# Masked maximum in one VectorE instruction a head, and a new order of transposes, row loads and last loads, in a two-layer transformer on one core

## The chip, the cores and the metric

The kernel runs on one core of a Trainium2 chip, in one launch. The metric is the device time of the whole execution in microseconds. Three runs of the kernel before took 1271.88, 1277.51 and 1279.24 us (median 1277.51). The profile was taken in an execution of its own of 1271.81 us.

## The reference

`x` is (4, 512, 512) in fp32: four batches of 512 tokens with 512 channels. Two pre-norm layers follow each other, each with an attention and a feed-forward part and a residual sum behind each:

```
x = x + attn0(layernorm(x))    # 32 heads of 16, softmax over all 512 keys, biases
x = x + ffn0(layernorm(x))     # one 512x512 matmul with dequantized weights, bias
x = x + attn1(layernorm(x))    # rotary q and k, causal mask, 32 heads of 16
x = x + ffn1(layernorm(x))     # three 512x512 matmuls with +-1 weights, relu between
```

The softmax needs the maximum of each row of scores (query by key). In the second layer the scores above the diagonal are masked first (-1e30).

## The kernel before

**Steps, quads and slots.** The attention is cut into 256 steps, 128 a layer. Four steps are a quad: four heads of one batch, all 512 queries and keys; there are 64 quads (v = 0 to 63). Every engine walks the same list of slots in program order, `slot(s)`, one attention step each; the engines meet only at semaphores.

**What one quad passes through.** SP loads the query and key rows of the quad from DRAM (`load_rows`, L612) into one of three buffers. Six slots ahead of its exponentials, PE makes the plain scores (`score_pair`, L1211, tile `s`), two pairs of heads a step, and VectorE takes their row maxima (`pair_max`): in the first layer one reduction of a pair (L898), in the second first the mask of the diagonal block, added in place (L896), and behind a semaphore the reduction. `max_split` (L906, L908) splits the maxima in two parts, PE transposes them (`max_transpose`, L1256, four small matmuls into a score bank), ScalarE copies them out (`copy_max`, L1078), and SP writes them as two more rows beside the query rows (`place_max`, L619). Only then can PE make the transposed, already shifted scores (`shifted_tile`, L1229, tile `st`, two banks). ScalarE exponentiates them (L1096, L1103), in the second layer GpSimd clears the masked corner (L838), and PE multiplies with the values and a column of ones (`weigh`, L1246, tile `o`). The sums go through DRAM to VectorE's reciprocal (L1045) and back to DRAM (`store_recs`, L646); the unnormalized output goes to `att_dram`.

**Dense work.** Everything else (projections, normalization transposes, feed-forward) is a list of units that a planner spreads over the slots (`CHUNKS`), one unit of 12 matmuls a slot in the first layer, about 8 matmuls a slot in the second. They run at the end of PE's slot; in slots 0 to 122 they share one bank (`d`), so a unit waits until VectorE has evacuated the one before. Where a slot has little dense work, PE runs `filler` matmuls (L1277) whose result nobody reads.

**The order around the change.** In slots with s % 4 == 2 PE transposes the maxima of the next quad. Before the change it does so behind the fillers and, where the slot's first dense unit isn't a normalization transpose, behind the first 3 of that unit's 12 matmuls. It waits there for the split maxima and for VectorE's first reduction of the slot. In the same slots VectorE does that reduction ahead of the evacuation (`early`).

SP issues all DMAs, in one program order. `load_rows(v)` stands first in slot 4(v-2); it waits for the last shifted tile of quad v-3 (end of PE's slot 4(v-2)-1) and issues four DMAs. Within a slot follow: attended loads (`load_attended`: values L596, reciprocals L597), x loads (L575), sums (L638), stores of Q/K parts (L655, L658, L665), x stores (L580), `store_recs`, `store_attended`, `place_max`.

**The tail.** The last batch's attended values are loaded by group of queries (`by_group`). The last group's load waits for the last quad's reciprocals in DRAM; VectorE multiplies (L1019), ScalarE and VectorE split (L1143, L1013), and the last quarter of each of the four O units' matmuls needs them. Then follow normalization, two hidden layers and the output, with fillers between.

Of the kernel before, what the change touches and what calls it, by code (L numbers as in the profile page):

```python
# [12 lines left out]
P = 128  # L13
# [32 lines left out]
SGN_MUL, SGN_ADD = 2 * P, 2 * P + KT  # L46
POWER = 2 * P + 2 * KT
# [5 lines left out]
def table_of_constants():  # L53
# [8 lines left out]
    c[:, MASK:MASK + P] = np.where(r[None, :] > r[:, None], NEG, 0.0)  # L62
# [142 lines left out]
def fillers():  # L205
# [8 lines left out]
    fill.update(zip(range(LAST + 11, LAST + 16), (8, 7, 7, 3, 6)))  # L214
    kept = {}
# [7 lines left out]
def sums_slots(v):  # L223


    if v == QUADS - 1:
        return 5, 6, 7
    return (7, 8, 9) if v == QUADS - 9 or v > QUADS - 4 else (7, 10, 11)
# [36 lines left out]
PIECES += [("sign", n, k, UNITS[FIND[PLACE[1, B - 1, 0], "V", QT - 1]].end + 1 + KT * n + k)  # L265
# [5 lines left out]
def x_slot(u):  # L271

    if u.kind == "T" and u.layer == 0 and not STAGES[u.stage][3]:
        return u.slot - 5
    if u.kind == "O":
        return STAGES[-1][4] + 3 if u.stage == len(STAGES) - 1 else u.slot - (1 if u.layer else 6)
# [28 lines left out]

LOADED_AT, TIMES_AT, SPLIT_AT = defaultdict(list), defaultdict(list), defaultdict(list)
# [77 lines left out]
def build(nc, io, out):  # L384
# [9 lines left out]
    with ExitStack() as ctx:  # L394
# [9 lines left out]
        const = sb("const", [P, KEPT])  # L404
# [22 lines left out]
        zeros = sb("zeros", [P, QT, QH])  # L427
# [7 lines left out]
        s_in = sb("s_in", [P, 3])  # L435
        s2x = sb("s2x", [P, 3])
# [7 lines left out]
        minus_set, minus_in, v_set, mask_added = sem("minus_set"), sem("minus_in"), sem("v_set"), sem("mask_added")  # L444
# [121 lines left out]
        with nc.Block() as block:  # L566

            @block.sync
            def _(sp):
# [12 lines left out]
                def load_attended(u):  # L582
                    m, q = order_of("O", u.idx), quads_until(u.layer, u.b) - (6 - 2 * u.n if by_group(u) else 0)
                    sp.wait_ge(vals_out, 16 * q)
                    sp.wait_ge(recs_out, 16 * q)
# [110 lines left out]
                def slot(s):  # L696
                    if s > 0 and s % QT == 0 and s // QT + 2 < QUADS:
# [723 lines left out]
```

## Time and profile before

| | |
|---|---|
| median of 3 runs | 1277.51 us |
| profiled execution | 1271.81 us |
| its span (first to last instruction) | 1270.0 us |
| mean granted TensorE clock | 0.991 |
| PE / DVE / ACT / POOL busy | 1196.8 / 943.6 / 657.0 / 413.9 us |

The 1.8 us between the profiled execution and its span lie outside the instructions. PE is TensorE, PEld its weight load, DVE VectorE, ACT ScalarE, POOL GpSimd, SP the engine that issues DMAs (SPq its DMA issues). Times in rows are microseconds, means in nanoseconds. `L898` is line 898 of the kernel before. The granted clock is 1.00 at 2.4 GHz and 0.50 at 1.2 GHz. The end of a matmul is modelled, so a matmul of 512 columns is listed with some 0.4 us while the next one starts 0.23 us behind it.

### The profile page before, as it was taken

How to read it: one execution, taken by the hardware profiler on the slowest of the kernel's cores; microseconds unless marked ns; L12 is line 12 of the kernel's file. 1: busy time of each engine (PE TensorE's matmuls, PEld its weight loads, DVE VectorE, ACT ScalarE, POOL GpSimd, SP SyncE). 2: the span in 40 equal slices, each digit the busy share in tenths (PEclk: the TensorE clock that was granted, in tenths of full speed). 3: DMA queues.
4: the chain of work that ended last, by engine and by line, in shares of the span. 5: the costliest groups of instructions: out<-in, count | busy, mean ns of one | idle time of the engine just before them, and what ended most of it. 6: DMA issues, size and time to landing. Idle time of an engine off the chain costs nothing.

```text
span 1270.0 us, 20200 instructions
## 1 busy us (share of the span) xinstructions
PE 1196.8 (94%) x6929; PEld 667.5 (53%) x6929; DVE 943.6 (74%) x1476; ACT 657.0 (52%) x1273; POOL 413.9 (33%) x586
## 2 busy tenths in 40 slices
PE   6999999999999989999999998999999998989978
PEld 4645555554444535455445554555545565555546
DVE  5775866767886768877688987998879688777443
ACT  3165655655664555644565444544444645645513
POOL 1142532104330143301431335453355443432410
PEclk9999999999999999999999999999999999989989
DMA  6756556476533653336633466344674363353220
GB/s 209 233 146 185 160 175 186 115 226 179 127 94 86 171 167 91 94 85 179 185 74 86 120 186 202 78 120 128 177 205 100 81 179 73 84 162 70 78 84 34
DMA packets 136592, 171.92 MB, mean 135 GB/s; under 512 B 31124, under 2 KB 61460, under 8 KB 136492
## 3 DMA queue, kind: packets, MB, share of 16 engines
q1 hardware_dynamic: 136492, 170.64, 48.5%
q8 instruction: 56, 0.92, 0.3%
q14 instruction: 44, 0.36, 0.1%
HBM read 92.94 MB, written 76.55 MB: 133 GB/s over the span
## 4 chain that ended last, share of the span: by engine, by line
PE 70%; DVE 11%; DMA 6%; issue 5%; ACT 3%; SPq 3%; POOL 1%; DVEq 0%; ACTq 0%
PE st L1229 13%; PE o L1246 11%; PE d L77 8%; PE d L78 6%; PE d L79 6%; PE s L1211 6%; DVE row_max L898 3%; PE s L77 2%; PE s L1256 2%; ACT probs L1103 2%; PE s L78 2%; PE s L79 2%; DMA k_rows<-qk_parts 2%; DMA tmp<-recs_dram 2%; PE s L1330 1%
## 5 line engine op out<-in xcount | busy, mean ns | idle before, releaser
L898 DVE TENSOR_REDUCE row_max<-s 128x2 f32<-128x1024 f32 (+3 forms) x512 | 516.5, 1018 | 64.0 <-PE s L1211 54.5
L1103 ACT ACTIVATE probs<-st 128x512 f32<-128x512 f32 (+1 forms) x768 | 404.6, 581 | 305.7 <-PE st L1229 304.8
L1229 PE MATMUL st<-q_rows,k_rows 50*128 50x512 f32 (+3 forms) x1024 | 324.1, 415 | 13.8 <-DMA q_rows<-max_rows 8.1
L1211 PE MATMUL s<-k_rows,q_rows 48*128 48x512 f32 (+3 forms) x1024 | 294.3, 402 | 10.1 <-DMA k_rows<-qk_parts 7.0
L1229 PEld LDWEIGHTS st<-q_rows,k_rows 50*128 50x128 f32 x1024 | 145.0, 185 | 253.1 <-ACT probs L1103 167.0
L1246 PE MATMUL o<-probs,v_all 128*17 128x512 f32 (+3 forms) x2048 | 228.9, 519 | 0.8 <-POOL probs L838 0.7
L896 DVE TENSOR_TENSOR s<-s,const 128x256 f32<-128x256 f32 x256 | 108.6, 424 | 66.8 <-PE s L1211 66.4
L1211 PEld LDWEIGHTS s<-k_rows,q_rows 48*128 48x128 f32 x1024 | 137.2, 186 | 18.2 <-DMA k_rows<-qk_parts 8.1
L77 PE MATMUL d<-w_hi,xT_hi 128*128 128x512 f32 x216 | 93.3, 432 | 12.0 <-DVE xT_lo L1013 7.5
L837 POOL TENSOR_TENSOR gate<-zeros 128x1 f32<-128x1 f32 x128 | 25.3, 197 | 222.3 <-ACT probs L1103 151.0
L77 PE MATMUL d<-xT_hi,w_hi 128*128 128x512 f32 x200 | 86.1, 431 | 8.3 <-DVE tmp L959 2.8
L1096 ACT ACTIVATE probs<-st 128x256 f32<-128x256 f32 (+1 forms) x128 | 57.8, 485 | 61.9 <-issue 44.6
L78 PE MATMUL d<-w_lo,xT_hi 128*128 128x512 f32 x216 | 85.8, 397 | 0.0
L79 PE MATMUL d<-w_hi,xT_lo 128*128 128x512 f32 x216 | 85.3, 395 | 0.0
L786 POOL TENSOR_TENSOR stage_lo<-tmp,stage_hi 128x512 fp32r<-128x512 f32 x32 | 40.4, 1282 | 135.9 <-ACT stage_hi L1136 135.9
L838 POOL TENSOR_SCALAR_AFFINE_SELECT probs<-probs 128x512 f32<-128x512 f32 x128 | 81.8, 639 | 0.0
L760 POOL TENSOR_SCALAR var_eps<-mean_var 128x1 f32<-128x1 f32 x64 | 18.0, 281 | 192.9 <-DVE mean_var L923 192.7
L78 PE MATMUL d<-xT_lo,w_hi 128*128 128x512 f32 x200 | 79.3, 396 | 0.0
L79 PE MATMUL d<-xT_hi,w_lo 128*128 128x512 f32 x200 | 79.0, 395 | 0.0
L1246 PEld LDWEIGHTS o<-probs,v_all 128*17 128x17 f32 x2048 | 34.0, 95 | 71.5 <-issue 69.0
L1078 ACT ACTIVATE max_rows<-s 8x512 fp32r<-8x512 f32 x64 | 37.4, 585 | 62.5 <-PE s L1256 62.3
L801 POOL TENSOR_TENSOR xa<-xa,bias 128x512 f32<-128x512 f32 x32 | 42.4, 1330 | 77.2 <-DMA xa<-in_L_attn_x 58.2
(172 smaller groups left out, 1742.6 us busy)
## 6 DMA issues: line engine op xcount, KB each, us to landing
q_rows<-qk_parts SPq DMA_DIRECT2D x128, 192.0 KB, 3.7
k_rows<-qk_parts SPq DMA_DIRECT2D x128, 192.0 KB, 4.5
qk_parts<-stage_hi SPq DMA_DIRECT2D x32, 512.0 KB, 2.8
qk_parts<-stage_lo SPq DMA_DIRECT2D x64, 256.0 KB, 3.5
att_dram<-o_rows SPq DMA_DIRECT2D x64, 256.0 KB, 3.3
qk_parts<-stage_hi SPq DMA_DIRECT2D x64, 256.0 KB, 3.6
xa<-in_L_attn_x SPq DMA_DIRECT2D x32, 256.0 KB, 4.5
tmp<-att_dram SPq DMA_DIRECT2D x31, 256.0 KB
```

The source lines that it names most:

```text
L77: pe.matmul(out, lhs_hi, rhs_hi, start=first, stop=False)
L78: pe.matmul(out, lhs_hi, rhs_lo, start=False, stop=False)
L79: return pe.matmul(out, lhs_lo, rhs_hi, start=False, stop=last)
L801: pool.tensor_tensor(xa[:, u.n, :], xa[:, u.n, :], bias[:, n, :], ALU.add).then_inc(signal, 1)
L838: pool.affine_select(diagonal, diagonal, [[0, QH], [1, P]], ALU.is_ge, 0.0, base=0, channel_multiplier=-1).then_inc(masked, 1)
L896: dve.tensor_tensor(diagonal, diagonal, masked_by, ALU.add).then_inc(mask_added, 1)
L898: dve.reduce_max(row_max[:, v % 2, qt, heads], scores(layer, i)[:, :, 0:n], AX_X)\
L1096: act.activation(probs[:, i % 2, pair:QH:2, q0:T], both[:, :, 0:T - q0], ACT.Exp, scale=SCALE)\
L1103: act.activation(probs[:, i % 2, h, q0:T], st_bank[h % 2][:, q0:T], ACT.Exp, scale=SCALE)\
L1211: mm = pe.matmul(scores(layer, i)[:, place, 0:n], q_rows[at:at + QK_ROWS, v % 3, pair, qt * P:(qt + 1) * P], k_rows[at:at + QK_ROWS, v % 3 ...
L1229: pe.matmul(st_bank[h % 2][:, into], k_rows[at:at + MAX_ROWS, v % 3, h // 2, k * P:(k + 1) * P], q_rows[at:at + MAX_ROWS, v % 3, h // 2, q ...
L1246: mm = pe.matmul(o_bank[32 * h:32 * h + HD + 1, q0:T], v_all[:, gb % 3, k, 8 * g + QH * quad + h, :], probs[:, i % 2, h, q0:T], start=k == ...
```

## The change

1. Second layer: mask and maximum are one `tensor_tensor_reduce` a head (two a pair) in place of one addition and one reduction a pair. It adds a bf16 mask over the whole width of the scores, writes them back and gives the maximum. The mask in the table of constants grows from 128 to 256 fp32 columns; the block of zeros for `max_split` is now a part of it, and GpSimd's memset of it is gone.
2. PE transposes the maxima ahead of fillers and dense work in slots before slot 122, and ahead of the fillers in later slots without dense work.
3. `load_rows(v)` moves from the head of slot 4(v-2) to slot 4(v-3)+3, behind that slot's loads and sums and ahead of its stores of parts. Most `store_recs` move two slots later, from 4v+11 to 4v+13.
4. Tail: the last group's values are loaded two slots ahead of its reciprocals, three of the four last x loads four slots ahead of them, the fourth one slot behind; 12 fillers stand ahead of the matmuls that need the last group.
5. GpSimd's pieces of the +-1 weights come three slots later.

The parts left out of the diff are the layout of the constants, the semaphore counts that follow from it, and declarations.

```diff
--- before.py
+++ after.py
...
@@ -212,6 +215,7 @@
         if passes < 6:
             fill[s] = (2 if passes == 0 else 0) if s < CAUSAL else int(6 - passes)
     fill.update(zip(range(LAST + 11, LAST + 16), (8, 7, 7, 3, 6)))
+    fill[LAST + 8] = 12
     kept = {}
     for s, n in fill.items():
         u = next(u for u in starts if u.slot >= s)
@@ -225,7 +229,9 @@

     if v == QUADS - 1:
         return 5, 6, 7
-    return (7, 8, 9) if v == QUADS - 9 or v > QUADS - 4 else (7, 10, 11)
+    if v == QUADS - 9 or v > QUADS - 4:
+        return 7, 8, 9
+    return 7, 10, 11 if v + 1 in (QUADS - 9, QUADS - 3) else 13


 SUMS_AT, RECS_AT, RECS_OUT_AT = ({4 * v + sums_slots(v)[i]: v for v in range(QUADS)} for i in range(3))
@@ -262,7 +268,7 @@
 PIECES = ([("ow", 0, k, 3 + 2 * k) for k in range(KT)] + [("ffn", 1, k, 12 + 4 * k) for k in range(KT)]
           + [("qkv", n, k, 43 + KT * n + k if n < 2 else 53 + 2 * k) for n in range(3) for k in range(KT)])
 PIECES += [("wo", 0, k, UNITS[FIND[PLACE[0, B - 1, 1], "F", QT - 1]].end + 1 + 2 * k) for k in range(KT)]
-PIECES += [("sign", n, k, UNITS[FIND[PLACE[1, B - 1, 0], "V", QT - 1]].end + 1 + KT * n + k)
+PIECES += [("sign", n, k, UNITS[FIND[PLACE[1, B - 1, 0], "V", QT - 1]].end + 4 + KT * n + k)
            for n in range(3) for k in range(KT)]
 assert all(p[3] < q[3] for p, q in zip(PIECES, PIECES[1:]))
 PIECE_AT = {slot: i for i, (_, _, _, slot) in enumerate(PIECES)}
@@ -273,7 +279,9 @@
     if u.kind == "T" and u.layer == 0 and not STAGES[u.stage][3]:
         return u.slot - 5
     if u.kind == "O":
-        return STAGES[-1][4] + 3 if u.stage == len(STAGES) - 1 else u.slot - (1 if u.layer else 6)
+        if u.stage == len(STAGES) - 1:
+            return LAST - 1 if u.n < QT - 1 else LAST + 4
+        return u.slot - (1 if u.layer else 6)


 X_AT = defaultdict(list)
...
@@ -579,23 +587,27 @@
                     dst = out if u.layer else x1_dram
                     sp.dma_start(dst[u.b, u.n * P:(u.n + 1) * P, :], xa[:, u.n, :]).then_inc(x_out[u.n], 16)

-                def load_attended(u):
+                def load_values(u):
+
                     m, q = order_of("O", u.idx), quads_until(u.layer, u.b) - (6 - 2 * u.n if by_group(u) else 0)
                     sp.wait_ge(vals_out, 16 * q)
-                    sp.wait_ge(recs_out, 16 * q)
                     if by_group(u) and u.n == 2:
                         sp.wait_ge(pieces, pieces_until("sign"))
                         sp.wait_ge(at_ready, m - 1)
                     else:
                         wait(sp, at_low, m - 1)
                     wait(sp, turned, pairs_until(u.stage))
-                    vals, recs_of = ((att_by_group[:, 0:HD, u.n, :], rec_by_group[:, u.n, :]) if by_group(u) else
-                                     (att_dram[u.layer, u.b, :, 0:HD, u.n, :, :].rearrange("h d g t -> h d (g t)"),
-                                      rec_dram[u.layer, u.b, :, u.n, :, :].rearrange("h g t -> h (g t)")))
-                    vals_to, recs_to = attended_tiles(u)
-                    sp.dma_start(vals_to, vals).then_inc(at_in[m % 2], 16)
-                    sp.dma_start(recs_to, recs_of.unsqueeze(1).to_broadcast([8, HD, T]))\
-                      .then_inc(at_in[m % 2], 16)
+                    vals = (att_by_group[:, 0:HD, u.n, :] if by_group(u) else
+                            att_dram[u.layer, u.b, :, 0:HD, u.n, :, :].rearrange("h d g t -> h d (g t)"))
+                    sp.dma_start(attended_tiles(u)[0], vals).then_inc(at_in[m % 2], 16)
+
+                def load_recs(u):
+
+                    m, q = order_of("O", u.idx), quads_until(u.layer, u.b) - (6 - 2 * u.n if by_group(u) else 0)
+                    sp.wait_ge(recs_out, 16 * q)
+                    of = (rec_by_group[:, u.n, :] if by_group(u) else
+                          rec_dram[u.layer, u.b, :, u.n, :, :].rearrange("h g t -> h (g t)"))
+                    sp.dma_start(attended_tiles(u)[1], of.unsqueeze(1).to_broadcast([8, HD, T])).then_inc(at_in[m % 2], 16)

                 def load_rows(v):
                     layer, b, g, quad, _ = of_step(QT * v)
@@ -694,10 +706,14 @@
                     sp.dma_start(probs[:, n % 2, :, :], w0[:, :, n * C:(n + 1) * C]).then_inc(w0_in[n % 2], 16)

                 def slot(s):
-                    if s > 0 and s % QT == 0 and s // QT + 2 < QUADS:
-                        load_rows(s // QT + 2)
                     for u in LOADED_AT[s]:
-                        load_attended(u)
+                        if u.idx != LAST_GROUP:
+                            load_values(u)
+                            load_recs(u)
+                    if s == LAST + 1:
+                        load_values(UNITS[LAST_GROUP])
+                    if s == LAST + 3:
+                        load_recs(UNITS[LAST_GROUP])
                     for u in X_AT[s]:
                         load_x(u)
                     if s == FIRST - 2:
@@ -725,6 +741,8 @@
                             sp.dma_start(s_in[:, n:n + 1], io[f"L1_ffn_s{n}"].to_broadcast([P, 1])).then_inc(bias_in, 16)
                     if s in SUMS_AT:
                         spread_sums(SUMS_AT[s])
+                    if s > 0 and s % QT == 3 and s // QT + 3 < QUADS:
+                        load_rows(s // QT + 3)
                     for u in DONE_AT[s - 1]:
                         if u.kind in "QK" and u.layer == 0:
                             store_parts(u)
...
@@ -891,17 +908,22 @@
                         wait(dve, parts_ready, v - 1)
                     dve.wait_ge(s_tile, 4 * j + 2 * i + 2)
                     if layer:
-                        diagonal = scores(layer, i)[:, :, n - P:n]
-                        masked_by = const[:, MASK:MASK + P].unsqueeze(1).to_broadcast([P, 2, P])
-                        dve.tensor_tensor(diagonal, diagonal, masked_by, ALU.add).then_inc(mask_added, 1)
-                        dve.wait_ge(mask_added, 2 * (j - STEPS // 2) + i + 1)
-                    dve.reduce_max(row_max[:, v % 2, qt, heads], scores(layer, i)[:, :, 0:n], AX_X)\
-                       .then_inc(s_max, 1)
+                        mask = const[:, MASK:MASK + T // 2].bitcast(BF16)
+                        for place in range(2):
+                            head = range(QH)[heads][place]
+                            s_of = scores(layer, i)[:, place, 0:n]
+                            masked_max = dve.tensor_tensor_reduce(s_of, s_of, mask[:, T - n:T], 1.0, NEG, ALU.add,
+                                                                  ALU.max, row_max[:, v % 2, qt, head:head + 1])
+                        masked_max.then_inc(s_max, 1)
+                    else:
+                        dve.reduce_max(row_max[:, v % 2, qt, heads], scores(layer, i)[:, :, 0:n], AX_X).then_inc(s_max, 1)

                 def max_split(v):
                     maxima = row_max[:, v % 2, :, :].rearrange("p q (u o) -> p q o u", o=2)
                     nothing = zeros[:, :, :].rearrange("p q (u o) -> p q o u", o=2)
                     dve.wait_ge(s_max, 8 * (v + 1))
+                    if v == 0:
+                        dve.wait_ge(const_in, 16)
                     wait(dve, maxT_done, v)
                     dve.tensor_tensor(max_parts[:, :, :, 0, :], maxima, nothing, ALU.add).then_inc(part_step, 1)
                     dve.wait_ge(part_step, v + 1)
...
@@ -1365,10 +1387,14 @@
                         score_pair(j, 1)
                     if 0 <= s < STEPS and not together:
                         shifted_tile(s, 3)
+
+
+                    turn = s % QT == 2 and 0 <= s + 2 < STEPS
+                    if turn and (s < CAUSAL or not CHUNKS[s]):
+                        max_transpose((s + 2) // QT)
+                        turn = False
                     if s in FILL_AT:
                         filler(*FILL_AT[s])
-
-                    turn = s % QT == 2 and 0 <= s + 2 < STEPS
                     for idx, begin, end in CHUNKS[s]:
                         if turn and UNITS[idx].kind != "T":
                             dense(UNITS[idx], begin, begin + 1)
@@ -1378,8 +1404,6 @@
                             turn = False
                         if begin < end:
                             dense(UNITS[idx], begin, end)
-                    if turn:
-                        max_transpose((s + 2) // QT)

                 pe.wait_ge(const_in, 16)
                 for s in range(FIRST, END + 1):
```

## Rows read from the trace of the kernel before

**Rows 1.** Busy time by stretch: start:end, length, engines busy, granted clock, DMA share, GB/s.
```profile
690.00:1000.00 310.00, 297.00 (x1912) 169.90 (x1910) 266.80 (x489) 150.08 (x315) 134.41 (x235) 0.99 0.53 140
...
sum 1270.00, PE 1196.81 PEld 667.47 DVE 943.59 ACT 657.05 POOL 413.89; mean PE 149.60 PEld 83.43 DVE 117.95 ACT 82.13 POOL 51.74
```

**Rows 2.** The chain that ended last, by engine (page, part 4).
```profile
PE 70%; DVE 11%; DMA 6%; issue 5%; ACT 3%; SPq 3%; POOL 1%; DVEq 0%; ACTq 0%
```

**Rows 3.** Waits of PE: who waited for whom, us in total, times, longest.
```profile
PE st L1229 <- DMA q_rows<-max_rows: 8.1, 4, 3.4
...
PE s L1211 <- DMA k_rows<-qk_parts: 7.0, 4, 3.4
```

**Rows 4.** Timeline of two first-layer slots: start, length, instruction, [idle before <- releaser].
```profile
165.66 1.23 DVE L898 TENSOR_REDUCE row_max<-s 128x2 f32<-128x1024 f32 x1 [1.49 <-PE s L1211]
...
167.60 0.51 PE L77 MATMUL d<-w_hi,xT_hi 128*128 128x512 f32 x1 [0.39 <-DVE stage_lo L948]
...
168.41 0.60 PE L1256 MATMUL s<-const,max_parts 128*8 128x128 f32 x4
...
384.36 0.50 PE L77 MATMUL d<-xT_hi,w_hi 128*128 128x512 f32 x1 [0.93 <-DVE tmp L959]
```

**Rows 5.** Timeline around 460 us: SP's issues (SPq) and PE's wait for rows.
```profile
455.57 2.83 SPq L665 DMA_DIRECT2D qk_parts<-stage_lo  x1
...
459.81 0.53 SPq L612 DMA_DIRECT2D q_rows<-qk_parts  x1
...
466.49 0.50 PE L1211 MATMUL s<-k_rows,q_rows 48*128 48x512 f32 x2 [3.39 <-DMA k_rows<-qk_parts]
```

**Rows 6.** Timeline around 775 us, second layer.
```profile
774.34 0.72 PE L1211 MATMUL s<-k_rows,q_rows 48*128 48x128 f32 x4 [1.02 <-DMA k_rows<-qk_parts]
...
775.69 0.24 DVE L1045 RECIPROCAL recs<-sums 128x16 f32<-128x16 f32 x1
775.76 1.47 PE L1277 MATMUL s<-const 128*128 128x512 bf16 x6
...
777.07 0.60 PE L1256 MATMUL s<-const,max_parts 128*8 128x128 f32 x4
...
783.36 0.50 PE L1229 MATMUL st<-q_rows,k_rows 50*128 50x512 f32 x1 [2.14 <-DMA q_rows<-max_rows]
```

**Rows 7.** Timeline at 1128 us, and busy time of the stretch behind it.
```profile
1128.16 0.79 PE L1229 MATMUL st<-q_rows,k_rows 50*128 50x512 f32 x1 [3.39 <-DMA q_rows<-max_rows]
...
1128.00:1133.00 5.00, 4.84 (x21) 3.00 (x22) 3.14 (x6) 2.70 (x5) 1.60 (x4) 0.50 1.03 231
```

**Rows 8.** Timeline of the last attended load, and busy time of two stretches there.
```profile
1220.02 0.62 SPq L596 DMA_DIRECT2D tmp<-att_dram  x1
...
1220.69 0.60 SPq L597 DMA_DIRECT2D tmp<-recs_dram  x1
...
1221.39 1.83 SPq L575 DMA_DIRECT2D xa<-x_dram  x4
1226.65 0.69 DVE L1019 TENSOR_TENSOR tmp<-tmp 128x512 f32<-128x512 f32 x1 [8.65 <-DMA tmp<-recs_dram]
...
1228.79 0.79 PE L77 MATMUL d<-w_hi,xT_hi 128*128 128x512 f32 x1 [7.52 <-DVE xT_lo L1013]
...
1221.00:1228.80 7.80, 0.28 (x3) 0.01 (x1) 1.39 (x2) 0.63 (x1) 0.00 (x0) 0.80 0.66 202
1228.80:1233.00 4.20, 4.20 (x11) 2.99 (x12) 2.42 (x5) 0.00 (x0) 0.72 (x2) 0.55 0.00 0
```

**Rows 9.** VectorE groups by shape: busy us, mean ns | idle before, releaser.
```profile
L898 DVE TENSOR_REDUCE row_max<-s 128x2 f32<-128x1024 f32 x320 | 383.8, 1215 | 57.4 <-PE s L1211 54.5
...
L896 DVE TENSOR_TENSOR s<-s,const 128x256 f32<-128x256 f32 x256 | 108.6, 424 | 66.8 <-PE s L1211 66.4
...
L984 DVE TENSOR_TENSOR xa<-d,xa 128x512 f32<-128x512 f32 x29 | 19.9, 686 | 15.2 <-PE d L79 15.2
...
L923 DVE BATCH_NORM_AGGREGATE mean_var<-stats 128x2 f32<-128x6 f32 x64 | 11.6, 182 | 2.2
```

More of the change, by code:

```diff
@@ L45 @@
 MASK = P
-SGN_MUL, SGN_ADD = 2 * P, 2 * P + KT
-POWER = 2 * P + 2 * KT
+SGN_MUL, SGN_ADD = P + T // 2, P + T // 2 + KT
+POWER = P + T // 2 + 2 * KT
 KEPT = POWER + 1
@@ L61, in table_of_constants @@
     c[:, POWER] = -0.5
-    c[:, MASK:MASK + P] = np.where(r[None, :] > r[:, None], NEG, 0.0)
+    mask = np.zeros((P, T), np.float32)
+    mask[:, T - P:] = np.where(r[None, :] > r[:, None], NEG, 0.0)
+    c[:, MASK:MASK + T // 2] = (mask.view(np.uint32) >> 16).astype(np.uint16).view(np.float32)
     pos = np.arange(T, dtype=np.float32)
@@ L303, in attended_at @@
     return times - (2 if u.n < 2 else 1), times, u.slot - 1
+LAST_GROUP = FIND[len(STAGES) - 1, "O", QT - 1]
 LOADED_AT, TIMES_AT, SPLIT_AT = defaultdict(list), defaultdict(list), defaultdict(list)
@@ L402, in bank @@
             return ctx.enter_context(nc.psum_tensor(name, [P, 512], F32))
-        const = sb("const", [P, KEPT])
+        const = sb("const", [P, KEPT + 6])
         w_hi = sb("w_hi", [P, 3, KT, C], F32R)
@@ L426, in build @@
         max_parts = sb("max_parts", [P, QT, 2, PARTS, QH // 2], F32R)
-        zeros = sb("zeros", [P, QT, QH])
+        zeros = const[:, MASK:MASK + QT * QH].rearrange("p (q h) -> p q h", q=QT)
         gate = sb("gate", [P, 2])
@@ L434, in build @@
         recs = sb("recs", [P, 2, 16])
-        s_in = sb("s_in", [P, 3])
-        s2x = sb("s2x", [P, 3])
+        s_in, s2x = const[:, KEPT:KEPT + 3], const[:, KEPT + 3:KEPT + 6]
         s_banks = ctx.enter_context(nc.psum_tensor("s", [P, 4, 512], F32))
@@ L443, in build @@
         const_in, bias_in, angles_in, vb_in = sem("const_in"), sem("bias_in"), sem("angles_in"), sem("vb_in")
-        minus_set, minus_in, v_set, mask_added = sem("minus_set"), sem("minus_in"), sem("v_set"), sem("mask_added")
+        minus_set, minus_in, v_set = sem("minus_set"), sem("minus_in"), sem("v_set")
         w0_in = [sem(f"w0_in{n}") for n in range(2)]
@@ L747, in slot @@
                         load_piece(PIECE_AT[s + 2])
-                sp.dma_start(const[:, :], io["consts"][:, 0:KEPT]).then_inc(const_in, 16)
+                sp.dma_start(const[:, 0:KEPT], io["consts"][:, 0:KEPT]).then_inc(const_in, 16)
                 for s in range(FIRST - 5, END + 1):
@@ L875, in _ @@
                 pool.memset(o_rows[0:PARTS, :], -1.0).then_inc(minus_set, 1)
-                pool.memset(zeros[:, :, :], 0.0).then_inc(v_set, 1)
                 for n in range(3):
                     pool.memset(v_all[:, n, :, :, HD:HD + 1], 1.0).then_inc(v_set, 1)
-                pool.wait_ge(v_set, 4)
+                pool.wait_ge(v_set, 3)
                 pool.wait_ge(const_in, 16)
@@ L968, in evacuate @@
                         if u.idx < len(START0):
-                            dve.wait_ge(v_set, 4)
+                            dve.wait_ge(v_set, 3)
                         vals = src[:, :].rearrange("p (h d) -> p h d", h=HEADS)
```

## The prediction

> **What bounds the kernel now.** I read the stretches first. PE is busy for 1196.8 of 1270 us; in 690 to 1000 us it is busy for 297 of 310 us while VectorE has 266.8 [rows 1]. The chain that ended last says the same: 70% PE, 11% VectorE, 6% DMA, 5% gaps without a cause [rows 2]. So the time is PE's program order plus its 73 us of idle time, and VectorE's work in the second layer is mostly cover, not bound. Third, PE's waits: two releasers have something to do with the moved DMAs, the placed maxima (8.1 us in 4 waits) and the key rows (7.0 us in 4) [rows 3]. Last, the timeline at each of these places and at the tail, where PE stands for 7.52 us in one piece [rows 8]. An edit is worth what it takes off one of these idle pieces, and what the clock loses behind them: after the stall at 1128 us PE works a whole 5.00 us stretch at granted 0.50, the 1.2 GHz level [rows 7].
>
> **Transposes ahead of dense work, first layer.** Rows 4 show the pattern of a slot with s % 4 == 2: VectorE's early reduction ends at 165.66 + 1.23 = 166.89, and only then does it evacuate the dense bank; PE is ready at 167.21, waits 0.39 us for that evacuation, does 3 matmuls, then the transposes at 168.41. In the new order the transposes come at 167.21: what they wait for ended at 166.89, so they start at once and fill the 0.39 us. The four last some 0.45 us (0.60 with a modelled end, less the overlap of about 0.15) [rows 4]. The timeline has 18 such slots. In 11 the stall is 0.32 to 0.40 us: 11 x 0.36 = 4.0 us. In five it is 0.92 to 1.36 us (one stands as 0.93 at 384.36) and the transposes cover 0.45 of it: 2.2 us. In two a row stall comes just before and VectorE is behind; there I count nothing. Gain 6.2 us.
> Against it: three slots (-2, 78, 110) have fillers and no dense unit. There the fillers cover a wait for VectorE that now shows first, and run afterwards. Two fillers last 0.49 us (six last 1.47 [rows 6]); three such slots cost at most 3 x 0.49 = 1.5 us, and at least nothing. I take 1.4, near the upper end, since these transposes start right behind the reduction that they wait for. Net gain 4.8 us.
>
> **Rows sooner.** At 455.57 SP stands 2.83 us in a store of parts that waits for GpSimd's low part, and only at 459.81 issues the query rows; the keys land 3.39 us too late for PE at 466.49 [rows 5]. In the new order the row loads stand ahead of those stores. The shifted tile that they wait for is done by then (before 454), so they go out near 455.6, 4.2 us sooner: the stall of 3.39 goes. Behind it is what the stall cost in clock: 3.4 us at half rate in place of full, 1.7, by the same pattern as in rows 7. A second stall of 1.75 us (at 622.87, the same stores ahead of the rows) goes too. The other two of the four are 1.02 [rows 6] and 0.87 us. There no store of parts stands ahead, only the `store_recs` issue of 0.6 us, so I take 0.7 + 0.7. Sum 3.4 + 1.7 + 1.75 + 1.4 = 8.2 us.
> What is queued behind the rows' wait now: stores of parts and of x in the slot, which go some 2 us later (four issues of 0.5 us). Parts have at least two units until their buffer is reused, and x stores several slots. I count nothing, and 2 us at worst.
>
> **Fillers behind the transposes, second layer.** At 775.76 six fillers last 1.47 us and the transposes start at 777.07, though the reduction they need ended near 775.77. The maxima then come 2.14 us late for PE at 783.36 [rows 6]. A twin lies at 935 to 945 us with 1.75 us. Transposes 1.2 us sooner take 1.2 from each, and with less than 1 us of idle time left the low clock behind each (about 3.4 us at half rate, 1.7 each) may not come. That is 2 x 1.2 + 2 x 1.7 = 5.8 us at best; if the writes of the maxima queue behind other loads all the same it is nothing. I take 4. The stall of 3.39 us at 1128.16 [rows 7] has dense work in its slot, so the order there stays and I leave it.
>
> **Tail.** Today SP issues values at 1220.02, reciprocals at 1220.69 and four x loads (1 MB) at 1221.39; VectorE starts at 1226.65 and PE at 1228.79 [rows 8]. Values, reciprocals and x share the DMA engines at 202 GB/s [rows 8]. In the new order values and three x loads are done before. The reciprocals go out at 1220.1 and land alone: 0.6 of issue, 256 KB at 202 GB/s = 1.3 us, and 1.3 us until the first bytes move, as now (1221.0 with 27 GB/s) gives about 1223.4, 3.1 us sooner. PE then starts near 1225.7. Twelve fillers (2.9 us) end at 1224.2, so they delay nothing, and the idle time is 1.5 us rather than 7.5. Then the stretch 1228.80 to 1233.00, granted 0.55, runs at full clock: 4.2 x 0.45 = 1.9 us. Gain 5.0; lower bound 2 (x alone out of the way), upper 6.
>
> **Mask and maximum in one.** A full-width pair costs 0.424 + 1.215 = 1.64 us now; the nearest row for one pass of 512 elements from PSUM with a second input is 0.686, so two heads cost 1.37 [rows 9]. The trace has no instruction with this accumulator. Bounds: 1.37 if the maximum is free; 2 x (0.686 + 0.608) = 2.59 if each head is passed a second time at the rate of the reduction. I take 1.5, near the pass itself. On 256 pairs that frees 20 to 50 us of VectorE, but PE sees it only where it waits for an evacuation behind an early reduction, some eight waits of 0.7 to 1.2 us in the second layer, 0.2 each: gain 1.5 us.
> The Trainium skill, "VectorE: DVE Perf Modes", section "Two Vector instructions with no wait between them", says that an operation that also writes out its accumulator is two instructions, the second an accumulator read. By that rule with the shortest VectorE row of this trace (0.182 [rows 9]) for the read the pair would take 1.74, no less than now, and this term of the sum would be 0 rather than 1.5. No run so far shows the read.
>
> **Other costs.** `store_recs` two slots later: the next reciprocal waits for it. Normally there is a slot between, but at 775.69 [rows 6] SP is a slot behind with parts and attended loads, and VectorE would stand 2 to 4 us there. Three such places, half hidden: 1.5 us (0 to 8). The constants grow by 64 KB, 0.3 us at 202 GB/s, ahead of x. The weight pieces move within slack of many slots: 0, since the unit that needs them comes more than 20 slots later.
>
> **Sum** against the profiled execution: 1271.8 - 4.8 - 8.2 - 4.0 - 5.0 - 1.5 + 1.5 + 0.3 = 1250.1 us, a gain of 21.7. The median before lies 5.7 us above its profiled execution, so on the scale of the medians 1277.5 - 21.7 = 1255.8; I say 1256. Its own range: unknowns of +-4 (maxima), +6.5 (reciprocals), 3 (tail) give 1246 to 1267.
>
> **Rivals.**
> *The stalls move instead of going.* The DMA engines are the queue, not SP: rows issued 4 us sooner land among attended loads, and the maxima wait behind them. For it: the write of the maxima before 1128.16 had nothing but loads in front of it. Against: the store that SP stood in at 455.57 is a wait, not a transfer. Then only the transposes and the tail remain, 4.8 + 3 = 8: 1269.7.
> *Late reciprocals.* `store_recs` and parts behind the rows hold VectorE in every quad with projections (some 24), 0.6 us each on PE beyond what is counted: 14 of 21.7 us gone, 1270, or at 1 us each 1279, no change.
> *VectorE becomes the bound, slower.* In 690 to 1000 us it is idle for 43 us over about 155 pairs, 0.28 a pair [rows 1]. If the new pair costs over 1.64 + 0.28 = 1.92 us, VectorE decides the second layer's pace, and each further 0.1 costs 25.6 us over 256 pairs. At 2.05 (a read of 0.34 a head) it is 33 us, less the other gains of 20: 1290. The accumulator read of the skill's page would be its mechanism. Against: the shortest operations here take 0.18.
> *It doesn't do what it says:* the rows' wait for the last shifted tile ends no sooner than now, so rows gain only where SP was behind. That is in the terms already.
>
> **Chances.** Forecast 0.62; stalls move 0.18; late reciprocals 0.10; VectorE bound 0.10. About 0.5% (6.4 us) is what a measurement of this kernel can tell from no change. Faster by more: all but a small part of the first, 0.60, two thirds of the second, 0.12, and 0.04 of the third: 0.76. Same: 0.13. Slower: the fourth and a rest, 0.11. The range 1244 to 1273 leaves out the slower case and a little on either side.
>
> **What would show it.** The first-layer slots with s % 4 == 2 shorter by 0.36, with no idle time ahead of L77; no wait of PE for key rows near 466 and 622; the maxima's wait at 783 and 944 under 1 us, and no stretch at granted 0.50 behind; PE's idle piece ahead of the last group's matmuls down from 7.5 to 1.5 us and full clock behind it; a masked maximum a head under 0.85 us. I am wrong if PE's waits on VectorE in the second layer grow, if reciprocals show idle time behind the store of the one before, or if the maxima come as late as now.

## The result, and the profile after

The changed kernel takes 1267.46 us (median of 12 runs, 1263.43 to 1269.18), the kernel before beside it 1274.65 us (12 runs). The ratio is 0.9932 with a 95% interval of 0.9914 to 0.9949: faster by 0.7%, which is 7.2 us by the medians and 8.7 us by the ratio, where 21.7 us were forecast. The execution with the profile took 1264.68 us, 7.1 less than that of before.

The first view is the busy time by stretch of the changed kernel, in the columns of [rows 1]. The first line is the same stretch of the second layer; the next two lie around 773 and 935 us.

```profile
690.00:1000.00 310.00, 291.86 (x1872) 166.21 (x1864) 228.35 (x784) 148.22 (x310) 133.48 (x231) 0.97 0.51 138
773.00:780.00 7.00, 6.68 (x32) 3.58 (x32) 3.75 (x17) 1.48 (x4) 0.00 (x0) 0.61 0.55 140
935.00:945.00 10.00, 7.65 (x36) 4.48 (x37) 5.44 (x20) 1.79 (x4) 0.69 (x2) 0.64 0.46 111
```

The page's first part gives each engine over the whole span:

```profile
PE 1198.5 (95%) x6941; PEld 668.1 (53%) x6941; DVE 886.9 (70%) x1988; ACT 655.5 (52%) x1273; POOL 412.7 (33%) x585
```

VectorE's work fell from 943.6 to 886.9 us over the span, and from 266.8 to 228.4 in the stretch, yet PE is busy there for 291.9 us, 5.1 less than in [rows 1], and the mean granted clock is 0.97, not 0.99. The loss sits in two places, where the granted clock means 0.61 and 0.64; it was 1.00 in both of these stretches of the kernel before. There PE ran in part at its 1.2 GHz level.

```profile
773.00:780.00 7.00, 5.58 (x44) 2.74 (x44) 6.21 (x10) 3.35 (x7) 5.01 (x7) 1.00 0.96 330
935.00:945.00 10.00, 7.58 (x51) 4.25 (x51) 7.06 (x12) 2.83 (x7) 5.57 (x9) 1.00 0.85 284
```

PE's waits, same columns as [rows 3] (changed kernel):

```profile
PE s L1233 <- DVE row_max L915: 13.6, 3, 6.9
PE s L1278 <- DVE row_max L919: 6.8, 10, 1.9
PE st L1251 <- DMA q_rows<-max_rows: 4.0, 2, 3.4
PE d L80 <- DVE xT_lo L1035: 3.9, 1, 3.9
PE s L1233 <- DMA k_rows<-qk_parts: 2.0, 4, 0.7
```

Set beside [rows 3] and [rows 8]: the waits for key rows fell from 7.0 to 2.0 us, those for the placed maxima from 8.1 to 4.0, the idle piece of the tail from 7.5 to 3.9. That is 12.7 us. Against it stands a line that had 0.4 us before: 13.6 us in three waits of the plain scores for a masked maximum. Who held VectorE is in its own waits, in the same view:

```profile
DVE recs L1067 <- DMA recs_dram<-recs: 31.4, 9, 8.1
```

And this is the first of the two places in the timeline (start, length, instruction, [idle before <- releaser]), where [rows 6] had its twin:

```profile
764.85 0.76 SPq L658 DMA_DIRECT2D recs_dram<-recs  x1
...
766.34 1.45 SPq L631 DMA_DIRECT2D q_rows<-max_rows  x2
...
771.62 0.25 DVE L1067 RECIPROCAL recs<-sums 128x16 f32<-128x16 f32 x1 [6.89 <-DMA recs_dram<-recs]
771.79 0.67 DVE L915 CUSTOM_DVE_ANT_0 s<-s,const 128x512 f32<-128x512 f32 x1
772.38 0.14 DVE L915 DVE_READ_ACCUMULATOR2_ANT row_max<- 128x1 f32 x1
...
773.03 0.14 DVE L915 DVE_READ_ACCUMULATOR2_ANT row_max<- 128x1 f32 x1
...
773.23 0.69 PE L1233 MATMUL s<-k_rows,q_rows 48*128 48x384 f32 x2 [5.74 <-DVE row_max L915]
```

SP issues the reciprocals' store of one quad at 764.85, behind parts and attended loads. The next quad's reciprocal waits for that store; it comes first in VectorE's program order, and the maxima behind it free the score banks. So, as the chain reads, PE stands for 5.74 us because a small store has not landed. At 937.24 the same chain gives 6.92 us. In [rows 6] the reciprocal at 775.69 had no wait.

### The profile page after: what moved, and what is told of

It is laid out like the page before. It is cut to its first block, busy times and chain, and to the rows that moved or that the text cites. A ratio compares the mean times of both kernels' runs of the same rounds, so it can differ in the third digit from the quotient of the medians.

```text
span 1262.4 us, 20708 instructions
## 1 busy us (share of the span) xinstructions
PE 1198.5 (95%) x6941; PEld 668.1 (53%) x6941; DVE 886.9 (70%) x1988; ACT 655.5 (52%) x1273; POOL 412.7 (33%) x585
## 4 chain that ended last, share of the span: by engine, by line
PE 76%; DVE 7%; DMA 5%; issue 3%; SPq 3%; ACT 3%; POOL 1%; DVEq 0%; ACTq 0%
PE st L1251 14%; PE o L1268 12%; PE d L80 8%; PE d L81 7%; PE d L82 7%; PE s L1233 7%; PE s L80 3%; DVE row_max L919 2%; PE s L1278 2%; PE s L81 2%; PE s L82 2%; DMA recs_dram<-recs 2%; ACT probs L1125 2%; PE d L1299 2%; PE d L1310 2%
## 5 line engine op out<-in xcount | busy, mean ns | idle before, releaser
L919 DVE TENSOR_REDUCE row_max<-s 128x2 f32<-128x1024 f32 x256 | 305.2, 1212 | 51.5 <-PE s L1233 50.8
L915 DVE CUSTOM_DVE_ANT_0 s<-s,const 128x128 f32<-128x128 f32 (+3 forms) x512 | 239.8, 514 | 108.4 <-PE s L1233 107.7
L1233 PE MATMUL s<-k_rows,q_rows 48*128 48x512 f32 (+3 forms) x1024 | 295.4, 402 | 16.1 <-DVE row_max L915 13.6
L855 POOL TENSOR_TENSOR gate<-const 128x1 f32<-128x1 f32 x128 | 25.7, 201 | 236.6 <-ACT probs L1125 166.2
L915 DVE DVE_READ_ACCUMULATOR2_ANT row_max<- 128x1 f32 x512 | 72.3, 141 | 0.0
```

The lines of the kernel that those rows point to most:

```text
L915: masked_max = dve.tensor_tensor_reduce(s_of, s_of, mask[:, T - n:T], 1.0, NEG, ALU.add, ALU.max, row_max[:, v % 2, qt, head:head + 1])
L919: dve.reduce_max(row_max[:, v % 2, qt, heads], scores(layer, i)[:, :, 0:n], AX_X).then_inc(s_max, 1)
L1233: mm = pe.matmul(scores(layer, i)[:, place, 0:n], q_rows[at:at + QK_ROWS, v % 3, pair, qt * P:(qt + 1) * P], k_rows[at:at + QK_ROWS, v % 3 ...
```

## The experiments

Ratios are to the kernel before, run on the same chip beside each group. "After" is the changed kernel. Lines such as L1067 shift by a few between kernels.

### Is it the late store of reciprocals?

My theory after the result: `store_recs`, moved from 11 to 13 slots behind its quad, costs the missing time. The rival: the rows, now issued ahead of parts and stores, delay everything behind them (the forecast's "stalls move"). Four kernels tell them apart.

**a_recs11**: after, the store at its old slot.

```diff
-    return 7, 10, 11 if v + 1 in (QUADS - 9, QUADS - 3) else 13
+    return 7, 10, 11
```

> The changed kernel with the stores of the reciprocals back in slot 4v+11, now behind the row loads of that slot. Theory 'late reciprocals' (in the changed kernel VectorE's reciprocal stands 6.89 and 8.09 us for the previous store near 772 and 936 us, PE then 5.74 and 6.92 us for a row maximum, and both places have low clock behind them): both stalls and the stretches at granted 0.50 behind them go, 12 to 16 us under the changed kernel, so 1.6 to 1.9% under the kernel before (ratio 0.981 to 0.984). Rival 'moved rows' (the row loads in their new place fill the DMA queue at these two places, and whatever store is in flight is late): the stall stays or goes to the maxima's write, ratio 0.990 to 0.995.

Measured: 1256.82 us (1256.38 to 1258.39), ratio 0.9862 (0.9839 to 0.9885). One number back in its place brings 10.6 us over after by the medians, and 8.9 us by the two ratios; this version beats both kernels. The gain is less than the 12 to 16 us expected. Its waits (us in total, times, longest):

```profile
PE st L1251 <- DMA q_rows<-max_rows: 9.2, 3, 3.5
DVE recs L1067 <- DMA recs_dram<-recs: 7.3, 3, 2.9
```

The reciprocals' wait shrank from 31.4 to 7.3 us and PE's 13.6 us behind it are gone. But the placed maxima rose from 4.0 to 9.2, and the key rows from 2.0 to 3.4. The spans agree with that balance: 13.6 - 5.2 - 1.4 = 7.0 us less idle time, 1262.4 - 1254.6 = 7.8 us less span. A likely reading is that the stalls in after gave late maxima time to land, and so hid part of them; it rests on one trace of each kernel.

**a_two_sems**: after, every DMA where it is; only what the reciprocal waits for is cut to its own buffer (and the loads of reciprocals wait for both counts).

```diff
-                        wait(dve, recs_out, 16 * v)
+                        wait(dve, recs_out[v % 2], 16 * (v // 2))
```

> The changed kernel with the order of its DMAs untouched, but two semaphores for the stores of reciprocals, one for each of the two buffers: VectorE then waits only for the store that last read the buffer it writes (two quads back), which has landed long before. Theory 'late reciprocals': as good as the run that stores in slot 4v+11, ratio 0.981 to 0.984, and no idle time of VectorE ahead of a reciprocal near 772 and 936 us. If the ratio stays at 0.990 to 0.995 the wait was a symptom, and the DMA queue ('moved rows') is the cause.

Measured: 1257.94 us, ratio 0.9866 (0.9841 to 0.9890), no different from a_recs11, and so also short of the ratio expected. VectorE's wait for the store is gone from the profile; PE's for the maxima is the larger of the two versions:

```profile
PE st L1252 <- DMA q_rows<-max_rows: 12.4, 4, 4.0
```

So the place of the store costs nothing measurable by itself. `recs` has two buffers, quad v overwrites what quad v-2 stored, but the single count asked for quad v-1's store too. It was this needless wait that the move made long.

**a_rows_back**: after, with only the row loads at the head of slot 4(v-2) again.

```diff
+                    if s > 0 and s % QT == 0 and s // QT + 2 < QUADS:
+                        load_rows(s // QT + 2)
...
-                    if s > 0 and s % QT == 3 and s // QT + 3 < QUADS:
-                        load_rows(s // QT + 3)
```

> The changed kernel with only the row loads back at the head of slot 4(v-2); the stores of reciprocals stay in slot 4v+13. Theory 'late reciprocals': the waits of VectorE for the stores stay (over 20 us in total), and the waits of PE for key rows near 466 and 622 us (3.39 and 1.75 us before) come back: 5 to 9 us over the changed kernel, ratio 0.998 to 1.001. Rival 'moved rows': the two stalls of 5.74 and 6.92 us go, and the time is no worse than that of the changed kernel, ratio 0.985 to 0.993.

Measured: 1270.04 us, ratio 0.9955 (0.9934 to 0.9975), 2.6 us above after, where 5 to 9 were expected; the two intervals overlap. Its waits:

```profile
DVE recs L1067 <- DMA recs_dram<-recs: 25.3, 10, 7.9
PE s L1233 <- DVE row_max L915: 12.5, 3, 6.8
PE s L1233 <- DMA k_rows<-qk_parts: 6.9, 4, 2.7
```

The stall of VectorE stays without the early rows, and the waits for keys are back at 6.9. The rival falls: the early rows don't cause the stall. What they are worth is less than expected.

**b_recs13**: the kernel before, with only the store moved two slots later.

```diff
-    return (7, 8, 9) if v == QUADS - 9 or v > QUADS - 4 else (7, 10, 11)
+    if v == QUADS - 9 or v > QUADS - 4:
+        return 7, 8, 9
+    return 7, 10, 11 if v + 1 in (QUADS - 9, QUADS - 3) else 13
```

> The kernel before with nothing but the stores of reciprocals two slots later (4v+13). Theory 'late reciprocals': this edit alone costs 8 to 15 us, ratio 1.006 to 1.012, with VectorE idle for 6 us or more ahead of a reciprocal at the two stage boundaries of the second layer (near 780 and 940 us). Rival 'moved rows': no difference, ratio 0.998 to 1.002.

Measured: 1285.65 us, ratio 1.0083 (1.0058 to 1.0109): 10.6 us slower from this edit alone. The timeline of b_recs13 shows the reciprocal and PE's wait of [rows 6]'s place:

```profile
777.74 0.67 SPq L648 DMA_DIRECT2D recs_dram<-recs  x1
...
780.70 1.45 SPq L621 DMA_DIRECT2D q_rows<-max_rows  x2
...
785.69 0.25 DVE L1047 RECIPROCAL recs<-sums 128x16 f32<-128x16 f32 x1 [7.53 <-DMA recs_dram<-recs]
...
787.58 0.69 PE L1213 MATMUL s<-k_rows,q_rows 48*128 48x384 f32 x2 [6.29 <-DVE row_max L900]
```

The reciprocal that waits for the store starts 8 us after the store's issue begins. Two ways of taking the wait out of after (-10.6 and -9.5 us by the medians, -8.9 and -8.4 by the ratios) and one of putting it into before (+10.6 us) give the same price within their intervals of 2 to 3 us to either side.

### What is each other part worth alone?

Each of these is the kernel before with one part of the change, and the store of reciprocals in its old slot.

**b_transposes**: only the order on PE.

```diff
+                    turn = s % QT == 2 and 0 <= s + 2 < STEPS
+                    if turn and (s < CAUSAL or not CHUNKS[s]):
+                        max_transpose((s + 2) // QT)
+                        turn = False
                     if s in FILL_AT:
                         filler(*FILL_AT[s])
```

> The kernel before with nothing but the new place of the transposes. As I worked it out: 6.2 us off in first-layer slots with s % 4 == 2, up to 1.4 back in three slots with fillers, and up to 5.8 off at 783 and 944 us where the transposes now stand ahead of fillers. In the changed kernel's trace the first slot cost more than I counted (a wait of 1.94 us and 3.4 us at granted 0.50 behind it), so I now expect 4 to 7 us, ratio 0.9945 to 0.997, and the maxima's waits at 783 and 944 us no shorter. Rival, that those waits do fall by 1.2 us each: 8 to 10 us, ratio 0.992 to 0.994.

Measured: 1272.80 us, ratio 0.9966 (0.9943 to 0.9989), 4.3 us (8.8 forecast for both layers). Its traced execution was the longest of the twelve, 1280.33 us. The place of [rows 6] in its timeline:

```profile
775.31 1.45 SPq L619 DMA_DIRECT2D q_rows<-max_rows  x2
...
781.77 0.49 PE L1229 MATMUL st<-q_rows,k_rows 50*128 50x512 f32 x1 [1.57 <-DMA q_rows<-max_rows]
```

The maxima are issued sooner, and PE still waits 1.57 us (2.14 before); the twin grew from 1.75 to 2.30 us. From the issue of the 8 KB writes to PE's use pass 6.5 us here (775.31 to 781.77), and 5.0 in the kernel before (778.31 to 783.36):

```profile
778.31 1.44 SPq L619 DMA_DIRECT2D q_rows<-max_rows  x2
```

What the earlier issue gained, the longer transfer took back. In the first layer the order does gain: from the transposes of slot -2 to those of slot 110 pass 544.7 us here (56.49 to 601.21) and 550.3 in the kernel before (57.48 to 607.77), 5.6 less.

**b_masked**: only mask and maximum in one, with the constants that belong to it.

```diff
-                        dve.tensor_tensor(diagonal, diagonal, masked_by, ALU.add).then_inc(mask_added, 1)
-                        dve.wait_ge(mask_added, 2 * (j - STEPS // 2) + i + 1)
...
+                            masked_max = dve.tensor_tensor_reduce(s_of, s_of, mask[:, T - n:T], 1.0, NEG, ALU.add,
+                                                                  ALU.max, row_max[:, v % 2, qt, head:head + 1])
```

> The kernel before with nothing but mask and maximum in one instruction a head. VectorE's busy time should fall by some 60 us (943.6 to 886.9 us in the changed kernel), and the time by 1 to 3 us, ratio 0.9975 to 0.9995, since PE was not waiting for VectorE in the second layer. Rival 'VectorE was the pace of the second layer': 8 us or more, ratio under 0.994.

Measured: 1271.83 us, ratio 0.9959 (0.9938 to 0.9981): 5.3 us, more than the 1 to 3 expected and the 1.5 of the forecast, though the interval reaches down to 2.4. PE's largest waits on VectorE between 690 and 1200 us, before:

```profile
PE s L1277 <- DVE xa L984: 2.5, 3, 1.1
PE s L1330 <- DVE xT_lo L942: 2.2, 3, 1.2
PE s L77 <- DVE xa L984: 1.6, 2, 1.0
```

and in b_masked:

```profile
PE s L1283 <- DVE xa L990: 1.9, 2, 1.0
PE s L1336 <- DVE xT_lo L948: 1.3, 2, 0.9
...
PE s L80 <- DVE xa L990: 0.2, 1, 0.2
```

6.3 us became 3.4 over these lines, and 9.6 became 5.4 over all of PE's waits for VectorE in that stretch: the evacuations behind early reductions come sooner, as the term had it, but by 4.2 us. The gain lies in the second layer: from the transposes of slot 122 to those of slot 250 pass 529.1 us before (663.55 to 1192.67) and 524.0 in b_masked (667.30 to 1191.33), 5.1 less.

**b_tail**: only the last group's loads apart and ahead, and twelve fillers.

```diff
         if u.stage == len(STAGES) - 1:
+            return LAST - 1 if u.n < QT - 1 else LAST + 4
...
+                    if s == LAST + 1:
+                        load_values(UNITS[LAST_GROUP])
+                    if s == LAST + 3:
+                        load_recs(UNITS[LAST_GROUP])
```

> The kernel before with nothing but the last group's loads, the x loads and the 12 fillers of the tail. Predicted 5.0 us off; the changed kernel's trace has the piece from the last copy of the outputs to PE's last quarter only 1.0 us shorter (15.85 to 14.87), since the last store of reciprocals lands 0.7 us later behind the values and the load takes 4.5 us where I took 3.4. So 1 to 3 us now, ratio 0.998 to 0.9992; rival, the predicted 5 us: 0.996.

Measured: 1275.99 us, ratio 0.9998 (0.9976 to 1.0020): nothing that can be measured, though the interval leaves room for up to 3 us. Its timeline, as [rows 8]:

```profile
1217.18 0.60 ACT L1100 ACTIVATE o_rows<-o 128x512 f32<-128x512 f32 x1 [1.62 <-PE o L1260]
...
1225.56 0.59 SPq L606 DMA_DIRECT2D tmp<-recs_dram  x1
1225.58 2.54 PE L1291 MATMUL st<-const 128*128 128x512 bf16 x11
...
1230.09 0.69 DVE L1033 TENSOR_TENSOR tmp<-tmp 128x512 f32<-128x512 f32 x1 [7.08 <-DMA tmp<-recs_dram]
...
1232.23 0.80 PE L77 MATMUL d<-w_hi,xT_hi 128*128 128x512 f32 x1 [4.11 <-DVE xT_lo L1027]
```

The idle piece is 4.11 us in place of 7.52 mainly because fillers stand in it. From the last copy of outputs (1217.18) to PE's last quarter pass 15.05 us; in the kernel before they were 15.85 (1212.94 to 1228.79), 0.8 more:

```profile
1212.94 0.60 ACT L1086 ACTIVATE o_rows<-o 128x512 f32<-128x512 f32 x1 [1.62 <-PE o L1246]
```

One trace of before flatters the old tail, though. The other four traced kernels with the old order need 16.26 us there (b_masked), 18.09 (b_recs13), 18.15 (b_rows) and 18.44 (b_transposes), while the eight with the new order lie between 14.33 and 15.05. So the chain lost 0.8 to 3.4 us, 2.6 between the two means, and b_tail's interval can't tell that from nothing.

**b_rows**: only the row loads moved (the diff of a_rows_back the other way).

> The kernel before with nothing but the row loads moved ahead; the stores of reciprocals stay in slot 4v+11. Predicted: 8.2 us off, 5.1 + 1.4 of it by the wait at 466 us with its clock and 1.75 at 622 us: ratio 0.993 to 0.996. Rival 'the stalls move': the maxima's waits at 783 and 944 us grow by what the key rows lose, and the ratio is 0.997 to 1.0.

Measured: 1272.92 us, ratio 0.9975 (0.9951 to 1.0000), 3.2 us. The ratio lies where the rival had it, not where the forecast did; but PE's waits for maxima only went from 8.1 us in 4 to 8.5 in 5, while those for key rows fell from 7.0 to 4.4, so the stalls did not move as the rival says. Near 466 us 1.40 of the 3.39 us are left (at 464.33).

The four parts alone sum to 0.34 + 0.41 + 0.02 + 0.25 = 1.02%. Together, without the late store (a_recs11), they give 1.38%; the intervals of 0.2% each don't tell these apart. The later pieces of the +-1 weights were not tried alone.

### Can the maxima be had sooner?

**a_fill_first**: a_recs11, and in the three slots with fillers and no dense unit (-2, 78, 110) the fillers ahead of the transposes again.

```diff
-                    if turn and (s < CAUSAL or not CHUNKS[s]):
+                    if turn and (s not in FILL_AT if s < CAUSAL else not CHUNKS[s]):
```

> The changed kernel with stores of reciprocals in slot 4v+11, and in the three early slots that have fillers and no dense unit (-2, 78, 110) the fillers ahead of the transposes again. If the wait of 1.94 us in the first of them and the 3.4 us at granted 0.50 behind it are the price of that place: 2 to 4 us under the run with the stores in 4v+11 alone (0.9862), ratio 0.983 to 0.985, with no low clock near 57 us. If they are hidden by the wait for the first maxima behind them: no difference.

Measured: 1256.76 us, ratio 0.9858 (0.9823 to 0.9894), against 0.9862 for a_recs11. No difference can be measured, though the interval of 4.5 us to either side does not exclude the 2 to 4 us either. The wait that it removes is real in the profile of after, in front of slot 0:

```profile
57.70 0.60 PE L1278 MATMUL s<-const,max_parts 128*8 128x128 f32 x4 [1.94 <-DVE row_max L919]
```

and so is the clock behind it (58.0 to 62.5 us at granted 0.62). But the two traces show little of it later: the transposes of slot 110 start at 596.77 us in a_fill_first and at 597.41 in a_recs11.

**a_act_max**: a_recs11, with ScalarE issuing the two writes of the maxima on its own queue right behind its copy, so that they pass SP's list.

```diff
+                    act.wait_ge(max_copied, v + 1)
+                    for odd in range(2):
+                        at = HALF * odd + QK_ROWS
+                        act.dma_start(q_rows[at:at + PARTS, v % 3, :, :].bitcast(F32),
+                                      max_rows[odd * 4:odd * 4 + 4, :].bitcast(F32)).then_inc(max_in, 16)
```

> The changed kernel with stores of reciprocals in slot 4v+11, and the maxima's two writes a quad issued by ScalarE right behind its copy, on its own DMA queue, in place of SP. With the stores in 4v+11 PE still waits 9.2 us in 3 waits for these writes (3.54, 2.35, 3.30) with 3 stretches of 6.8 us at granted 0.50. Theory 'they queue behind SP's loads': the three waits fall under 1 us and the clock stays up, 8 to 14 us less, ratio 0.975 to 0.980. Rival 'the DMA engines themselves are busy': the waits stay, and ScalarE loses what the issues take, ratio 0.986 to 0.992.

Measured: 1291.29 us, ratio 1.0123 (1.0091 to 1.0156): slower by 2.7% than a_recs11, and outside both expectations. One issue in its timeline, and two of PE's waits:

```profile
170.86 1.35 ACTq L1102 DMA_DIRECT2D q_rows<-max_rows  x2
```

```profile
PE st L1254 <- DMA q_rows<-max_rows: 21.9, 14, 4.5
...
PE st L1254 <- ACT probs L1128: 11.7, 21, 1.0
```

A pair of issues takes ScalarE 1.35 us, time in which it does not exponentiate: PE's waits for exponentials rose to 11.7 from 4.1 us in 12 in a_recs11. ScalarE also waits for its own copy before it issues. And the maxima did not come in time more often: 14 waits in place of 3. In a_recs11 there was little to gain at the issue: SP issues the maxima 0.61 us behind the start of ScalarE's copy in the median quad, as ScalarE does here, and 1.22 to 1.66 us behind it at the three waits, while from the issue to PE's use pass 6.05 to 6.66 us there. The time goes by behind the issue; what it is spent on stays open.

**a_both**: both edits.

> Both edits of the two runs beside it in one kernel. If their gains add up: ratio 0.973 to 0.979.

Measured: 1294.53 us, ratio 1.0132 (1.0090 to 1.0173), as a_act_max; there were no gains to add up.

## Why the prediction was off, step by step

The direction held, and the time lies in the range stated; the size did not hold, a third of the gain came. That the time lies in the range is in part luck: terms that were too large (rows, maxima, tail) stand against one that was too small (mask and maximum), and the measured 1267.46 lies nearer to the 1269.7 and 1270 of two rivals than to the 1256 of the forecast, so that only the experiments tell which cause it was. The working failed in one term above all, and in several smaller ones.

**Late reciprocals, +1.5 us: the step that failed.** The mechanism was named, even the row: "at 775.69 SP is a slot behind ... and VectorE would stand 2 to 4 us there. Three such places, half hidden: 1.5 us (0 to 8)." Measured: 6.89 and 8.09 us at two places, of which PE saw 5.74 and 6.92, and three waits of 13.6 us in all; the whole costs 8.4 to 10.6 us, above the upper bound of 8 that the term had. Three errors made it small. By the prediction's own figures three places of 2 to 4 us, half hidden, are 3 to 6 us, not 1.5. The wait at each place was put at 2 to 4 us, while a store has to be issued, queue and land: 764.85 to 771.62, 6.8 us. And "half hidden" had no reason: the reciprocal stands ahead of the maxima in VectorE's program order, and of 6.89 and 8.09 us PE saw 5.74 and 6.92. The rival "late reciprocals" had this mechanism, at 0.6 us in each of 24 quads, 14 us in all; it was two large stalls and a small one instead.

**Fillers behind the transposes, second layer, -4.0: not there.** The sum's own lower case ("if the writes of the maxima queue behind other loads all the same it is nothing") is what came out, whether or not for that reason: 2.14 became 1.57, its twin 1.75 became 2.30 in b_transposes; in a_recs11 the waits for maxima total 9.2 us against 8.1 before. The low clock behind them stayed too: 774 to 781 us at granted 0.55 there.

**Tail, -5.0: 1 to 3 in the traces, nothing in the runs.** I let the reciprocals land alone 3.3 us after the issue. They took 4.5 us (1225.56 to 1230.09 in b_tail), and in after 4.55 (1214.81 to 1219.36), and they were not alone: the fourth x load goes out 0.7 us behind them. The store in front of them landed 0.7 us later than before (the next load is issued 2.68 against 1.98 us behind it), probably since the values load now stands between the two. The fillers then made the idle piece look shorter than the chain got. And the 1.9 us for full clock behind it did not come: the first 5.5 us behind the wait have granted 0.69 in after and 0.57 in b_tail, against 0.66 in the kernel before.

```profile
1212.13 0.54 SPq L658 DMA_DIRECT2D recs_dram<-recs  x1
...
1214.81 0.59 SPq L610 DMA_DIRECT2D tmp<-recs_dram  x1
...
1219.36 0.69 DVE L1041 TENSOR_TENSOR tmp<-tmp 128x512 f32<-128x512 f32 x1 [7.26 <-DMA tmp<-recs_dram]
...
1221.49 0.50 PE L80 MATMUL d<-w_hi,xT_hi 128*128 128x512 f32 x1 [3.94 <-DVE xT_lo L1035]
```

**Transposes ahead of dense work, first layer, -4.8: right, 5.6 in the trace of b_transposes.** The slot of [rows 4], in the timeline of after:

```profile
166.02 1.23 DVE L919 TENSOR_REDUCE row_max<-s 128x2 f32<-128x1024 f32 x1 [1.31 <-PE s L1233]
...
167.50 0.60 PE L1278 MATMUL s<-const,max_parts 128*8 128x128 f32 x4
167.96 0.50 PE L80 MATMUL d<-w_hi,xT_hi 128*128 128x512 f32 x1
```

The transposes stand in the gap and the dense matmul behind them has no idle time. The slots without a dense unit cost up to 1.94 us of wait, more than the 0.5 each assumed, without a difference that the runs can show (a_fill_first).

**Rows sooner, -8.2: most of the waits, less than half of the time.** SP issued the query rows at 450.48, ahead of the parts; the wait of 3.39 us of [rows 5] is 0.72 at 459.39 in after:

```profile
450.48 2.92 SPq L624 DMA_DIRECT2D q_rows<-qk_parts  x2
...
459.39 0.49 PE L1233 MATMUL s<-k_rows,q_rows 48*128 48x512 f32 x2 [0.72 <-DMA k_rows<-qk_parts]
```

Of the 7.0 us of waits 5.0 went, where the term had 6.5, and the clock is 1.00 from 459 to 464 us. Yet the edit by itself brought 3.2 us to before and its removal cost after 2.6. At which step the rest was lost stays open; in b_rows 1.40 us of the first stall were left.

By the start of the maxima's transposes, after is 9.5 us ahead of before at slot 122, the end of the first layer, where the terms for it (4.8 + 6.8) say 11.6. It has 12.1 at slot 150, then loses: 6.9 at slot 158 behind the first stall, 3.4 at 194 behind the second, 7.6 at the end. a_recs11 stands at 10.4, 11.3, 8.4, 9.6 and 15.4.

**Mask and maximum in one, -1.5: larger, 5.3.** The mechanism was right, the size was not: the term had some eight waits, 0.2 us off each, and the trace has 4.2 us off all of them. By shape, columns as in [rows 9] (after):

```profile
L915 DVE CUSTOM_DVE_ANT_0 s<-s,const 128x512 f32<-128x512 f32 x128 | 85.5, 709 | 17.2 <-PE s L1233 17.1
L915 DVE DVE_READ_ACCUMULATOR2_ANT row_max<- 128x1 f32 x512 | 72.3, 141 | 0.0
```

The accumulator read is an instruction of its own, 512 of them, as the rule of the Trainium skill has it ("VectorE: DVE Perf Modes", section "Two Vector instructions with no wait between them"). The sum that I drew from that rule, 1.74 us a pair, did not come: each read of 0.14 begins before the reported end of its pass, and the pair takes 773.03 + 0.14 - 771.79 = 1.38 us, against 1.64. The measurement decides: close to the lower bound, the pass by itself. By that rule the prediction had put this term at 0; "VectorE becomes the bound" falls as well.

**Without the late store** the sum would have said 23.2 us. a_recs11 gave 18.2 (1275.01 - 1256.82). Missing are 4 of the maxima, some 5 of the rows and 2 or more of the tail, against some 4 more from the masked maximum and 1 from the transposes. None of these is known to better than some 2 us.

## What to carry to other kernels

Before moving a DMA, list who waits for it in program order and what is queued behind that waiter; at stage boundaries, where the issuing queue runs behind, price the whole time from issue to landing and count it in full if the waiter also frees the bottleneck's buffers. A semaphore that counts all transfers, where a buffer needs only its own, turns a harmless move into a stall: one count per buffer took that wait out of the trace here and brought 8.4 to 9.5 us. And fillers in an idle piece hide in the profile how little the chain behind it gained: measure from the chain's first event, and in more than one execution, since here that stretch took 15.85 to 18.44 us with the same code in it.

## What the runs showed that I had not expected

- 8 KB transfers took far longer than their bytes in busy stretches: 6.8 to 8 us from issue until the reciprocal ran, 5.0 to 6.5 us for the maxima, at 330 GB/s on the core's queues around 773 us before and 278 GB/s from 764.8 to 771.6 us in after. What holds them (other packets ahead in the same engines, or the landing itself) was not isolated.
- A pair of DMA issues costs the issuing engine some 1.4 us, on SP (1.45) as on ScalarE (1.35). On ScalarE that comes out of the exponentials.
- Two stalls of 5.74 and 6.92 us were followed by granted clocks of 0.61 over 7 us and 0.64 over 10 us, with PE busy for 6.68 of the 7.00 us in the first.
- Where the stalls of 13.6 us were gone, PE waited 5.2 us more for maxima.
